# Token experts with their statistics made in the stage before and tiles normalized four ahead; a third P per unit added on VectorE in token attention

**Profile.** How to read it: one execution, slowest core, us unless ns; L and a number is a source line. 1 busy time by engine, 2 the same in 40 slices (tenths; PEclk the granted TensorE clock), 3 DMA queues, 4 the chain that set the end, 5 groups by cost and what they waited for, 6 DMA issues and landing times.

```text
span 2637.9 us, 34138 instructions
## 1 busy us (share of the span) xinstructions
PE 2340.3 (89%) x12790; PEld 1427.5 (54%) x12790; DVE 1413.7 (54%) x2155; ACT 1089.9 (41%) x2283; POOL 1158.5 (44%) x827
## 2 busy tenths in 40 slices
PE   6989999789979999989999995698888588768998
PEld 3333443357734444446444444487566456657887
DVE  6778678257635555535555532311554545445556
ACT  1667567423214444432444440322322456633223
POOL 2546547234336787865787881333431122000000
PEclk7999999989999999999999997699899799979999
DMA  6445332141100000000000010363130340011000
GB/s 126 122 84 99 67 70 63 46 111 1 1 0 6 14 14 14 14 9 1 10 14 14 13 18 5 72 173 71 17 81 33 81 99 1 1 36 37 1 1 33
DMA packets 136594, 110.29 MB, mean 42 GB/s; under 512 B 74759, under 2 KB 114165, under 8 KB 136429
## 3 DMA queue, kind: packets, MB, share of 16 engines
q1 hardware_dynamic: 99277, 107.16, 15.2%
q0 software_dynamic: 36864, 0.15, 4.1%
q10 hardware_dynamic: 288, 0.79, 0.2%
HBM read 83.11 MB, written 12.35 MB: 36 GB/s over the span
## 4 chain that ended last, share of the span: by engine, by line
PE 72%; DVE 12%; ACT 6%; DMA 3%; issue 2%; POOL 2%; SPq 2%; ACTq 0%; DVEq 0%; POOLq 0%
PE PS L115 70%; ACT g_SS L1320 3%; SPq L141 2%; POOL c_AC L119 2%; DVE g_SS L119 2%; DVE a_MX L728 1%; ACT a_P L834 1%; DVE g_st L1249 1%; PE PS L347 1%; DMA a_KS<-a_KL 1%; PE PS L1168 1%; DVE X L129 1%; DMA a_r<-a_RQ 1%; DVE f_TM L119 1%; DVE X L391 0%
## 5 line engine op out<-in xcount | busy, mean ns | idle before, releaser
L340 POOL DMA_INDIRECT adj<-e_EE,e_IX x256 | 404.1, 1578 | 459.1 <-DMA adj<-e_EE,e_IX 345.8
L119 POOL TENSOR_TENSOR c_AC<-c_AC,c_P 128x1024 f32<-128x1024 f32 x192 | 475.4, 2476 | 140.0 <-DVE c_AC L119 128.6
L1690 DVE TENSOR_REDUCE c_MX<-PS 128x2 f32<-128x1024 f32 x256 | 313.6, 1225 | 202.7 <-PE PS L115 201.9
L1770 ACT ACTIVATE c_P<-PS 128x1024 f32<-128x1024 f32 x256 | 249.7, 1023 | 220.5 <-PE PS L115 217.7
L728 DVE TENSOR_REDUCE a_MX<-PS 128x2 f32<-128x1024 f32 x256 | 303.0, 1219 | 55.3 <-PE PS L115 53.3
L834 ACT ACTIVATE a_P<-PS 128x512 f32<-128x512 f32 x512 | 270.7, 602 | 87.5 <-PE PS L115 85.3
L115 PE MATMUL PS<-c_P,c_VV 128*64 128x512 f32 x1024 | 247.7, 605 | 0.0
L124 POOL TENSOR_SCALAR e_EQ<-e_KR,e_KC 128x128 bf16<-128x128 f32 x256 | 162.0, 633 | 160.5 <-DMA e_KR<-adj_key 122.1
L115 PE MATMUL PS<-a_QS,a_KS 64*128 64x512 f32 x512 | 193.8, 460 | 21.8 <-ACT a_P L834 8.7
L115 PE MATMUL PS<-a_KS,a_QS 48*128 48x512 f32 x512 | 170.9, 477 | 10.6 <-DMA a_QS<-a_QH 4.9
L115 PEld LDWEIGHTS PS<-a_QS,a_KS 64*128 64x128 f32 x512 | 83.9, 189 | 173.2 <-ACT a_P L834 96.8
(11 more groups left out here) (476 smaller groups left out, 4581.0 us busy)
## 6 DMA issues: line engine op xcount, KB each, us to landing
e_KR<-adj_key SPq DMA_DIRECT2D x64, 256.0 KB, 3.5
f_W<-in_L_ffn_w SPq DMA_DIRECT2D x16, 1024.0 KB, 6.5
c_RB<-c_r SPq DMA_DIRECT2D x60, 128.0 KB
g_FB<-in_fside_1x16xSxS SPq DMA_DIRECT2D x8, 616.0 KB, 8.1
a_QS<-a_QH SPq DMA_DIRECT2D x32, 128.0 KB, 4.5
adj<-e_zt SPq DMA_DIRECT2D x16, 256.0 KB, 4.5
adj<-e_EE,e_IX POOLq DMA_INDIRECT x256, 3.2
d_AJ<-adj SPq DMA_DIRECT2D x8, 512.0 KB, 6.9
```

Source lines behind the costliest of these rows:

```text
L119: return v.e.tensor_tensor(o, a, b, op)
L340: g.e.indirect_dma_start(self.adj, bass.IndirectOffsetOnAxis(ap=self.IXE[:, k:k + 1], axis=0), self.EE[:, k:k + 1], None, compute_op=ALU.a ...
L1690: v.e.reduce_max(MX[:, w % 2, :, qt, kh], bank(0, 2).rearrange("p (h n) -> p h n", h=2), AX, negate=True).then_inc(*smax_dve.up())
L1770: s.e.activation(PB[t % NP][:, :, :].rearrange("p h n -> p (h n)"), bank(2 + 2 * (t % 2), 2), ACT.Exp, scale=0.125).then_inc(*st_act.up())
```

**Old kernel.**

- median of 3 runs: 2642.21 us
- the profiled execution, its span: 2639.72 us, 2637.9 us
- TensorE busy: 2340.3 us (89%)
- VectorE, ScalarE, GpSimd busy: 1413.7, 1089.9, 1158.5 us
- first expert to the last sum into X: 1710.94 to 1844.20 us
- granted TensorE clock, 1645 to 1712 us: 0.64
- granted TensorE clock, 1712 to 1845 us: 1.00

**Reference program.**

```python
def attn_block(q_src, k_src, v_src):          # token attention: 16 heads of 64, 1024 tokens, batch 2
    dots = einsum('bhid,bhjd->bhij', q, k) * SCALE
    attn = softmax(dots, axis=-1)
    out = einsum('bhij,bhjd->bhid', attn, v)
    return out @ Wo + bo
x = layernorm(x + attn_block(...))
...
x_attn = ln(x) * ln_g + ln_b                  # token experts: 8 experts, 2 x 128 tokens each
x_attn = x_attn @ attn_w + attn_b + x
g = x_attn.reshape(2, 8, 128, 256)
h = gelu(einsum('metd,edf->metf', g, w1) + b1)
y = einsum('metf,efd->metd', h, w2) + b2
x = layernorm(x + gelu(y @ next_w + next_b))
```

**Change tried.** In token attention VectorE adds the first three P of a unit in two additions and GpSimd the other five; the loop issues three edge additions a unit. After each normalization VectorE also makes the tile's mean and variance for the next layernorm. In the token experts the opening statistics are gone, normalized tiles have a buffer of their own (f_TN) and run four tiles ahead, and the closing normalization is spread: statistics behind each expert's sums, twelve tiles normalized and transposed from the seventh expert's end on and in the eighth, four behind it. At most 44 edge additions are issued there, for 52.

```diff
 stage_c, schedule
-                    if n == 3:
-                        yield "acc0", w
-                    if n > 2:
+                    if n in (3, 4):
+                        yield "add", w, n - 3
+                    if n > 3:
                         yield "acc", w, n - 1
...
-                    if n in (1, 5):
+                    if n in (1, 3, 5):
                         yield "send", 1
 stage_c, vector
-            elif kind == "acc0":
-                w, = a
-                v.wait_ge(st_act, 8 * w + 2)
-                if w > 1:
+            elif kind == "add":
+                w, more = a
+                t = 8 * w + more
+                v.wait_ge(st_act, t + 2)
+                if more:
+                    v.wait_ge(acc_dve, 2 * w + 1)
+                elif w > 1:
                     v.wait_ge(sum_pe, w - 1)
-                tt(v, AC[w % 2][:, :, :], PB[8 * w % NP][:, :, :], PB[(8 * w + 1) % NP][:, :, :],
+                tt(v, AC[w % 2][:, :, :], (AC[w % 2] if more else PB[t % NP])[:, :, :], PB[(t + 1) % NP][:, :, :],
                    ALU.add).then_inc(*acc_dve.up())
...
                 standard(K, v, t, X[:, t, :]).then_inc(*norm_done.up())
+                v.wait_ge(norm_done, t + 1)
+                v.step(v.e.bn_stats(K.SA[:, t, 0:6], X[:, t, :]))
+                v.e.bn_aggr(K.SA[:, t, 6:8], K.SA[:, t, 0:6]).then_inc(*stat_dve.up())
 stage_c, gpsimd
-                g.wait_ge(acc_dve, w + 1)
+                g.wait_ge(acc_dve, 2 * (w + 1))
 stage_f
+    tiles = [e + 8 * m for e in range(8) for m in range(2)]
+    LATE = (slice(0, 6), slice(6, 8))
+    def schedule():
+        for i in range(20):
+            if i < 16:
+                yield "turn", i
+            if 2 <= i < 18:
+                yield "a", i - 2
+            if i >= 4:
+                yield "turn_g", i - 4
+        for e in range(8):
+            n = 0
+            for f in range(8):
+                yield "h", e, f
+                if e == 7:
+                    yield "xt", f
+            for d in range(2):
+                yield "y", e, d
+                if e == 7:
+                    yield "xt", 8 + 2 * d
+                    yield "xt", 9 + 2 * d
+            if e == 6:
+                yield "root", 0
+            for m in range(2):
+                yield "o", e, m
+        yield "root", 1
+        for n in range(12, 16):
+            yield "xt", n
 stage_f, vector
-        v.e.tensor_copy(CC[:, :], bank(7)[:, 0:84]).then_inc(*cc_dve.up())
-        stats_dve(K, v, var_dve, sd_act, lambda i: None)
-        for i in range(19):
...
+        v.wait_ge(sd_act, 1)
+        v.step(v.e.reciprocal(SA[:, :, 8], SA[:, :, 9]))
+        for i in range(3):
+            norm(i)
+        v.wait_ge(cc_pe, 1)
+        v.e.tensor_copy(CC[:, :], bank(0)[:, 0:84]).then_inc(*cc_dve.up())
+        norm(3)
...
+            if kind == "a":
...
                 tt(v, TM[:, t % 4, :], TM[:, t % 4, :], AB[:, :], ALU.add).then_inc(*at_dve.up())
+                if t + 4 < 16:
+                    norm(t + 4)
...
+                if e == 7 and d == 0:
+                    for m in range(2):
+                        v.wait_ge(xt_act, 10)
+                        landmarks(m, 0, 5)
+            elif kind == "root":
+                r, = a
+                es = LATE[r]
+                if r:
+                    v.step(v.e.bn_aggr(SA[:, 15, 6:8], SA[:, 15, 0:6]), var_dve)
+                v.wait_ge(root_act, r + 1)
+                v.step(v.e.reciprocal(by_half[:, :, es, 8], by_half[:, :, es, 9]))
+                for n in range(12 if r else 0, 16 if r else 6):
+                    normed(n)
+            elif kind == "h":
+                e, f = a
+                if e == 7 and f < 6:
+                    normed(6 + f)
...
                 tt(v, X[:, i, :], X[:, i, :], tm, ALU.add).then_inc(*sum_dve.up())
+                v.wait_ge(sum_dve, n + 1)
+                v.step(v.e.bn_stats(SA[:, i, 0:6], X[:, i, :]))
+                if n < 15:
+                    ins = v.e.bn_aggr(SA[:, i, 6:8], SA[:, i, 0:6])
+                    if n == 11:
+                        ins.then_inc(*var_dve.up())
-        v.wait_ge(sum_dve, 16)
-        stats_dve(K, v, var_dve, sd_act, lambda i: None)
-        for i in range(16):
-            standard(K, v, i, X[:, i, :]).then_inc(*x_dve.up())
...
+    def landmarks(m, first, last):
+        a, b = 8 * m + first, 8 * m + last
+        return v.e.tensor_reduce(K.ahead.XL[:, :, 8 * a:8 * b],
+                                 XT[:, :, 128 * a:128 * b].rearrange("p c (m l) -> p c m l", l=16), AX, ALU.add)
 stage_f, gpsimd
-        K.edges.send(g, 52)
+        K.edges.send(g, 44)
```

More of the change, by code:

```diff
@@ L1438, in stage_c @@
     xv_pe, xv_act, v_pe, v_act, v_dve = K.signals(5)
-    wo_pe, wo_dve, var_dve, sd_act, norm_done, xt_pe, xt_act = K.signals(7)
+    wo_pe, wo_dve, var_dve, sd_act, norm_done, stat_dve, xt_pe, xt_act = K.signals(8)
     W = 32
@@ L1549, in added @@
     def added(t):
-        return (acc_dve, t // 8 + 1) if t % 8 < 2 else (acc_pool, 6 * (t // 8) + t % 8 - 1)
+        w, n = divmod(t, 8)
+        return (acc_dve, 2 * w + max(n, 1)) if n < 3 else (acc_pool, 5 * w + n - 2)
     def tensor(_):
@@ L1633, in tensor @@
                 w, = a
-                pe.wait_ge(acc_pool, 6 * (w + 1))
+                pe.wait_ge(acc_pool, 5 * (w + 1))
                 bank_free(7)
@@ L1898, in stage_f @@
     YT = [sb(c, f"f_YT{i}", [128, 2, 256]) for i in range(2)]
+    TN = sb(c, "f_TN", [128, 4, 256])
     TM = sb(c, "f_TM", [128, 4, 256])
@@ L1901, in stage_f, with xt_bank @@
     CC = sb(c, "f_CC", [128, 84])
-    aw_in, cr_in, rows_in, nw_in = [K.landing() for _ in range(4)]
+    aw_in, cr_in, rows_in, nw_in, ahead_in = [K.landing() for _ in range(5)]
     w1_in = [K.landing() for _ in range(2)]
     w2_in = [K.landing() for _ in range(2)]
-    cc_pe, cc_dve, var_dve, sd_act, n_dve, nt_pe, nt_act = K.signals(7)
+    cc_pe, cc_dve, sd_act, n_dve, nt_pe, nt_act = K.signals(6)
     a_pe, a_dve, at_dve, gt_pe, gt_act = K.signals(5)
     h_pe, h_act, y_pe, y_dve, o_pe, o_dve, gelu_act, sum_dve = K.signals(8)
-    x_dve, xt_pe, xt_act, xl_dve = K.signals(4)
-    ahead_in = K.landing()
+    var_dve, root_act, x_dve, xt_pe, xt_act, xl_dve = K.signals(6)
     gt_pair = [GT[:, k, :].rearrange("p (m t) -> p m t", m=2) for k in range(2)]
+    SA = K.SA
+    by_half = SA[:, :, :].rearrange("p (m e) n -> p m e n", m=2)
+    tiles = [e + 8 * m for e in range(8) for m in range(2)]
[26 more added lines that the diff above has]
+            yield "xt", n
+    jobs = list(schedule())
+    def xt_bank(n):
+        return 7 if n < 12 else (7, 0, 1, 2)[n - 12]
     def tensor(_):
@@ L1915, in tensor @@
         pe.wait_ge(cr_in, 4)
-        pe.e.transpose(bank(7)[:, 0:84], CR[:, :], K.ident[0:84, 0:84]).then_inc(*cc_pe.up())
-        for i in range(19):
-            if i < 16:
+        pe.e.transpose(bank(0)[:, 0:84], CR[:, :], K.ident[0:84, 0:84]).then_inc(*cc_pe.up())
+        for job in jobs:
+            kind, *a = job
+            if kind == "turn":
+                i, = a
                 pe.wait_ge(n_dve, i + 1)
@@ L1921, in tensor @@
                     pe.wait_ge(nt_act, 2 * (i - 1))
-                transposed(K, pe, TM, i % 4, 2 + i % 2, nt_pe)
-            if 1 <= i < 17:
-                t = i - 1
+                transposed(K, pe, TN, i % 4, 2 + i % 2, nt_pe)
+            elif kind == "a":
+                t, = a
                 bk = 4 + t % 2
@@ L1931, in tensor @@
                 mm(pe, bank(bk)[:, 0:256], XT[:, 1, 128 * t:128 * t + 128], AW[:, 1, :], False, True).then_inc(*a_pe.up())
-            if i >= 3:
-                t = i - 3
+            elif kind == "turn_g":
+                t, = a
                 pe.wait_ge(at_dve, t + 1)
@@ L1936, in tensor @@
                     pe.wait_ge(gt_act, t - 1)
-                elif t == 1:
-                    pe.wait_ge(cc_dve, 1)
                 transposed(K, pe, TM, t % 4, 6 + t % 2, gt_pe)
-        for e in range(8):
-            w1, w2, ht, yt = W1[e % 2], W2[e % 2], HT[e % 2], YT[e % 2]
-            for f in range(8):
+            elif kind == "h":
+                e, f = a
                 bk = f % 3
-                o = bank(bk)[:, 0:256]
+                n = 8 * e + f
                 pe.wait_ge(w1_in[e % 2], e // 2 + 1)
                 pe.wait_ge(gt_act, 16)
-                n = 8 * e + f
+                pe.wait_ge(cc_dve, 1)
                 if f > 2:
@@ L1952, in tensor @@
                 for k in range(2):
-                    ins = mm(pe, o.rearrange("p (m t) -> p m t", m=2), w1[:, k, 128 * f:128 * f + 128],
+                    ins = mm(pe, bank(bk)[:, 0:256].rearrange("p (m t) -> p m t", m=2), W1[e % 2][:, k, 128 * f:128 * f + 128],
                              gt_pair[k][:, :, 128 * e:128 * e + 128], k == 0, k == 1)
                 ins.then_inc(*h_pe.up())
-            for d in range(2):
-                bk = 3 + d
+            elif kind == "y":
+                e, d = a
```

(77 more changed lines are left out.)

**After the run.** Faster: a run takes 1.2% less time than it did.

The changed kernel took 2610.24 us (median of four runs, 2603.99 to 2614.78) against 2642.55 us (four runs, 2637.25 to 2645.50): a ratio of 0.9878, 95% interval 0.9852 to 0.9904, or 32 us less. The gain is small, 1.2%, and clear of the noise. The profiled execution took 2614.78 us (span 2613.0 us).

| stretch | before | after | difference |
|---|---|---|---|
| first row of maxima sent (DMA of c_m) to the last unit's sum | 800.4 | 809.5 | +9.1 |
| to the first scaled tile of the experts | 67.8 | 58.4 | -9.4 |
| to the first expert | 51.6 | 25.5 | -26.1 |
| to the last sum into X | 132.8 | 138.7 | +5.9 |
| to TensorE's first work of the fourth part | 18.2 | 6.2 | -12.0 |

What follows compares the result with a forecast made beforehand. Token attention was taken as set by TensorE, the experts' front as a chain that four tiles ahead would leave to TensorE's own pace. Terms: +3 - 6 - 15 - 5 = -23 us, 2619 us, range 2607 to 2632.

Steps and rivals of the forecast that it cites:

- four terms: Whole kernel: token attention +3, experts' front -6 and -15, the end -5 us; sum -23 us.
- the experts' front loop: 16 tiles before the first expert: with four tiles ahead TensorE's own work sets the pace, 51.6 to some 36 us, -15 us.
- token attention: Token attention's 32 units: the third P on VectorE delays TensorE 0 to 0.2 us a unit, +3 us; GpSimd unchanged.
- the statistics moved forward: Experts' front: ScalarE waits only for the constants, but the stage starts 2.5 us later; net -6 us.
- the closing work: Experts' end: of 17.7 us about 5 remain; transposes and table loads give back some 8; -5 us.
- the slow start: Experts' front loop: a start at the lower granted clock, included in some 36 us for the loop.
- The worry: Token attention: each added VectorE addition holds up TensorE by its whole 1.25 us, 40 us in 32 units, 2656 us; slower 0.04.
- GpSimd loses one addition and gains one edge addition a unit: no change: Token attention: GpSimd's swap of one addition for one edge addition in each unit costs nothing.
- the forecast's 2.5 us for five tiles: Experts' front: statistics behind the last five normalizations, estimated 0.6 us each with their steps, start the stage 2.5 us later.
- this loss: Last two experts: transposes and the root's table loads inside them give back some 8 us.

**Why the prediction was right, and which of its terms were not.**

The forecast was 2619 us, 23 us less, as a sum of four terms. The kernel took 2610 us, 32 us less, inside the range of 2607 to 2632. The terms missed by -11 us (the experts' front loop), +6 (token attention), -3 (the statistics moved forward) and -1 (the closing work); that they cancel in part, and so leave the sum inside the range, is luck.

**Main cause.** The look-ahead in the experts' front. In it tiles are normalized four ahead of the product that TensorE makes. With the old order of this loop put back and everything else changed, the kernel took 2633.51 us, 0.9987 of the kernel before (0.9973 to 1.0000), for 0.9878 with the look-ahead: some 28 of the 32 us. Before, a tile's transpose, scaling, product, addition and the next tile's normalization followed one another, 51.6 us for 16 tiles; four tiles ahead the loop took 25.5 us.

**The loop was forecast at -15 us and gave -26.** The mechanism was right, TensorE's own work sets the pace, and two sizes were wrong. A tile was put at 1.7 us, from 0.88 us for the product and a guess for four transposes; in the trace the transposes follow each other every 0.11 us and a tile takes 1.30 us. And the slow start was put at some 9 us; it took 4.7 (25.5 less 16 times 1.30), for only the first products ran at the low clock (the product of a tile takes 1.9 us there, 1.03 us from 1665 us on), where the loop before had stayed low for some 33 us. The clock's part was measured apart: with the old order and a second product per tile that nobody reads, the full clock came from the second tile on, the loop took 44.1 us instead of 51.3, and the kernel 2626.72 us instead of 2633.51. So in the old order the clock that a busier TensorE is granted is worth some 7 of the 26 us, and the other 19 need the new order: the old one takes 2.6 us a tile even at the full clock, for 1.30. The split was measured in the old order alone.

**Token attention was forecast at +3 us and cost about 9.** The worry was VectorE's added addition holding up TensorE unit by unit; it did not, a unit in the loop takes 22.32 or 22.40 us before and after. The step that failed is "GpSimd loses one addition and gains one edge addition a unit: no change". GpSimd closes this stage: the last unit's sum waits for it. That wait did not grow (11.1 us before, 10.8 us after); GpSimd's backlog reached TensorE sooner, through the five buffers of P. In the last units ScalarE waited 8.2 us, for 2.7, until GpSimd had freed them, TensorE 2.7 us for ScalarE, and TensorE's granted clock fell to 0.69 over 11 us; counted from the first row of maxima it came to the last sum 9.4 us later. An edge addition between two sums costs GpSimd 1.9 us, but the third one of a unit follows the second with nothing between, waits for its landing, and costs 4.1 us; a unit at the end takes 23.0 us for 20.5. With this part of the change alone the kernel took 2646.38 us for 2638.01, a ratio of 1.0025 (1.0011 to 1.0039), and the last sum came 8.4 us later. With two edge additions and the rest as changed it came 6.7 us earlier than with three, and GpSimd needed 19.0 us a unit. The third P costs on its own account too: at the end of the first half TensorE waits 6.20 us for GpSimd's sum with two or three edge additions, 4.11 us with two P on VectorE and the rest as changed. Whether two edge additions also make the whole kernel faster was not shown: 0.9866 (0.9841 to 0.9892) and 0.9878 (0.9852 to 0.9904) overlap.

**The statistics moved forward: forecast -6 us, measured -9.4** from token attention's last sum to the first scaled tile. The constants, copied at 1657.58, are what ScalarE waits for, at 1658.07; that is 8.9 us less from the stage's first load. The statistics did reappear behind the last normalizations, about 1 us a tile for 0.35; the forecast's 2.5 us for five tiles is a little less than five times its own 0.6 us a tile, and in the chain of waits four of the five count. The output products ahead of them took 31.1 us in that chain for 34.2 (sixteen matmuls take 3.47 or about 5 us, and after the change more of the groups took the shorter time). This is not the statistics' doing: in the kernel before with token attention's sums and edge additions alone changed, the products took 31.7 us and the whole stretch 66.4, so that some 8 of the 9.4 us are left for the change.

**The closing work: forecast -5 us, measured -6.** It shrank from 18.2 to 6.2 us behind the last sum, and the experts took 5.9 us longer (138.7 us for 132.8), with twelve tiles' transposes and two loads of ScalarE's tables inside the last two. The forecast had put this loss at some 8 us, without a row for it.

**Not forecast:** 2.5 us at the start of the fourth part, where GpSimd's memset now stands behind the stage's edge additions. The profile shows it (TensorE waits 3.18 us there); no run took it away alone. In two other kernels with the same experts' stage TensorE waited 0.67 and 1.16 us and the stretch was 0.3 and 0.4 us longer than before, so the cost lies between 0.3 and 2.5 us. Where those additions ended in time, with the old loop order put back, the wait was not there.

**What to carry to other kernels.**

Lay out one tile of a loop as a chain across engines before asking what each engine is busy with: at 3.2 us a tile and 1.3 us of TensorE's work, the look-ahead is worth more than any single operation in it, and part of the gain can come back as clock. Work moved between engines is priced by what stands next to it on its queue: an edge addition between two sums cost GpSimd 1.9 us, one behind another edge addition 4.1. And an engine that closes a stage is on the path there however idle it is in the middle; ask of every part of a change by itself what it does to the time at which that engine ends, and which buffers it holds back on the way.

**What the runs showed of the hardware.**

TensorE was granted more clock for work that nobody needs. In the old order of the experts' front loop the granted clock over the loop was 0.67, with TensorE busy for 35.9 of 51.3 us, and 0.96, with 39.7 of 44.1 us, once each product was made twice; the products fell from 1.72 to 0.88 us. The two durations, almost two to one, fit the two levels, 1.2 and 2.4 GHz. The Trainium skill, "TensorE: Matmul & The Clock Gate", Part 1, gives these two as the clock of an idle and of a busy TensorE; the rows agree.

VectorE's first addition of a unit has both inputs in SBUF, the memory in which GpSimd's additions work too. With a third P on VectorE its mean went from 1249 to 1503 ns; the median stayed at 1.22 us, and the longest, 4.19 us, ran beside GpSimd's additions in the last unit. GpSimd's sums took 2.34 to 3.25 us before and after. The Trainium skill, "GPSIMD Engine Reference", section 8 (Key points), says that the two engines share their interfaces to SBUF, with contention for VectorE's instructions with two inputs there; the trace fits this, and no run here took the neighbour away.

A load of ScalarE's tables took 1.28 us in the rows.
